# Ranks of panel 5 ahead of attention's last products, and ScalarE's share in weighting panel 6

## The diff under test

The ranks of panel 5 are formed right behind the first transposed rows, in bank 1 (block 0's second bank) and no longer in bank 5, ahead of the last block's products of attention; ScalarE copies them out between its drains of blocks 1 and 2. At the end, ScalarE multiplies panel 6's results by their weights in place, eight products, and VectorE adds them in two additions of 512 columns, where it made eight operations of 128 columns that multiply and add. The stores of panels 5 and 6 are split between the queues of SyncE and ScalarE, two row groups each.

```diff
--- before.py
+++ after.py
@@ -1409,6 +1409,7 @@
                 drain_sums(act, w, (1,))
                 if layer == 1 and not more:
                     experts.turned(act, 0)
+                    ranks_out(act, FIRST, PS[:, 1, 0:(SUB + 1) * E])
                 drain_sums(act, w, (2, 3))
                 if layer == 1 and more and w >= 1:
                     if w >= 2:
@@ -1600,6 +1601,8 @@
             w_arg = stage_sem(L + "w_arg")
             w_exp = stage_sem(L + "w_exp")
             x_ready = stage_sem(L + "x_ready")
+            last_ready = stage_sem(L + "last_ready")
+            y_weighted = stage_sem(L + "y_weighted")
             stored = stage_sem(L + "stored")
             at_cols = [None] * SLOT_GROUPS
 
@@ -1631,10 +1634,16 @@
             def y_rows(g):
                 return ysb[g // half_y][:, g % half_y]
 
-            def store(eng, c):
+            def store(eng, c, groups=range(GROUPS)):
                 xv = X[:].rearrange("p (c s) f -> p c (s f)", s=SUB)
-                for g in range(GROUPS):
+                for g in groups:
                     eng.dma_start(out_g[g][:, c, :], xv[32 * g:32 * g + 32, c, :]).then_inc(stored, 16)
+
+            def bring_back(eng, part, panels):
+                eng.wait_ge(y_sent[part], 16 * PART_TILES[part])
+                whole = ys[0:2 * N, :].rearrange("(p c n) f -> p c (n f)", p=P, c=PANELS)
+                for c in panels:
+                    eng.dma_start(yk[c // SUB][:, c % SUB], whole[:, c, :]).then_inc(y_back[c], 16)
 
             def sync(sp):
                 def load_rows(part):
@@ -1645,12 +1654,6 @@
                             max_val=sum(PART_ROWS) - P, skip_runtime_bounds_check_because="counted on the chip")
                         for s in range(tiles_of(g)):
                             sp.dma_start(xsb[:, g, s, :], xs[bass.ds(rows[s], P), :]).then_inc(xs_in[g], 16)
-
-                def results(part):
-                    sp.wait_ge(y_sent[part], 16 * PART_TILES[part])
-                    whole = ys[0:2 * N, :].rearrange("(p c n) f -> p c (n f)", p=P, c=PANELS)
-                    for c in PART_PANELS[part]:
-                        sp.dma_start(yk[c // SUB][:, c % SUB], whole[:, c, :]).then_inc(y_back[c], 16)
 
                 pad_experts(sp, 0)
                 for k in range(ROWS_KEPT):
@@ -1664,11 +1667,11 @@
                 sp.wait_ge(table_ready, 2)
                 sp.wait_ge(padded, 16 * (2 + 2 * E))
                 load_rows(1)
-                results(0)
-                results(1)
-                for c in PART_PANELS[1]:
-                    sp.wait_ge(x_ready, c + 1)
-                    store(sp, c)
+                bring_back(sp, 0, PART_PANELS[0])
+                bring_back(sp, 1, PART_PANELS[1])
+                for n, c in enumerate(PART_PANELS[1]):
+                    sp.wait_ge(last_ready, n + 1)
+                    store(sp, c, range(GROUPS // 2))
                 sp.wait_ge(stored, 16 * GROUPS * PANELS)
 
             def gpsimd(pool):
@@ -1711,6 +1714,7 @@
 
                 pe.wait_ge(acc_out, 4 * PANELS + 1)
                 turn_rows(pe, 0)
+                ranks(pe, FIRST, lambda a, b: PS[:, 1, a:b])
                 pe.wait_ge(table_ready, 1)
                 columns_of(0)
 
@@ -1747,7 +1751,7 @@
                     if u:
                         wait_y_read(pe, u)
                     else:
-                        pe.wait_ge(ranks_in, FIRST + 1)
+                        pe.wait_ge(acc_out, 4 * PANELS + 3)
                     for s in range(tiles_of(g) if g >= 0 else SUB):
                         if s == 2 and ahead >= 0:
                             if ahead == GROUPS_FIRST:
@@ -1767,8 +1771,7 @@
                     last.then_inc(y_done, 1)
 
                 pe.wait_ge(weights_low, 2)
-                pe.wait_ge(acc_out, 4 * PANELS + 3)
-                ranks(pe, FIRST, lambda a, b: PS[:, 5, a:b])
+                pe.wait_ge(ranks_in, FIRST + 1)
                 for u, g in enumerate(UNITS):
                     if u < 2:
 
@@ -1819,7 +1822,6 @@
                     cols = share_of(part)
                     nc.scalar.activation(wts[:, 1, cols], wts[:, 0, cols], ACT.Exp).then_inc(w_exp, 1)
 
-                ranks_out(act, FIRST, PS[:, 5, 0:(SUB + 1) * E])
                 for u, g in enumerate(UNITS):
                     for b in range(HB):
                         high(u, b)
@@ -1848,6 +1850,18 @@
                 act.wait_ge(x_last, 1)
                 store(act, PANELS - 1)
 
+                c = PART_PANELS[1][1]
+                act.wait_ge(y_back[c], 16)
+                for k in range(2):
+                    for s in range(SUB):
+                        y = yk[c // SUB][:, c % SUB, (2 * s + k) * F:(2 * s + k) * F + F]
+                        t = SUB * c + s
+                        last = nc.scalar.activation(y, y, ACT.Identity, scale=wts[:, 2 + k, t:t + 1])
+                    last.then_inc(y_weighted, 1)
+                for n, c in enumerate(PART_PANELS[1]):
+                    act.wait_ge(last_ready, n + 1)
+                    store(act, c, range(GROUPS // 2, GROUPS))
+
             def vector(dve, finish_last):
                 link = linker(dve, chain)
 
@@ -1910,7 +1924,7 @@
                                                               comb[:, s, e:e + 1], X[:, t, :], ALU.mult, ALU.add)
                     last.then_inc(yd_in, 1)
 
-                def combine(c):
+                def combine(c, ready):
                     dve.wait_ge(y_back[c], 16)
                     for k in range(2):
                         for s in range(SUB):
@@ -1920,7 +1934,7 @@
                                                                   ALU.mult, ALU.add)
                         if k == 0:
                             link(last)
-                    last.then_inc(x_ready, 1)
+                    last.then_inc(ready, 1)
 
                 tile_ends(dve, 0, table_link)
                 batches = {1: (0, 2), 3: (2, 4), 6: (4, 8), 9: (8, 12), 12: (12, 18)}
@@ -1961,12 +1975,20 @@
                     if g in batches:
                         destinations(*batches[g])
                     if u in A_BACK:
-                        combine(A_BACK.index(u))
+                        combine(A_BACK.index(u), x_ready)
                 combine_all(len(UNITS) - 1)
                 dve.wait_ge(yd_in, E)
                 nc.vector.sem_inc(x_last, 1)
-                for c in PART_PANELS[1]:
-                    combine(c)
+                combine(PART_PANELS[1][0], last_ready)
+                c = PART_PANELS[1][1]
+                t = slice(SUB * c, SUB * c + SUB)
+                for k in range(2):
+                    y = yk[c // SUB][:, c % SUB].rearrange("p (s k f) -> p k s f", s=SUB, k=2)[:, k]
+                    dve.wait_ge(y_weighted, k + 1)
+                    last = nc.vector.tensor_tensor(X[:, t, :], X[:, t, :], y, ALU.add)
+                    if k == 0:
+                        link(last)
+                last.then_inc(last_ready, 1)
 
             return Experts(sync, gpsimd, tensor, scalar, vector, turned, first_rows)
```

## What the kernel has to compute

```python
x = x + _L0_gnn_ref(_layernorm(x), adj, ...)
x = x + _L0_ffn_ref(_layernorm(x)[None], ...)[0]
x = x + _L1_gnn_ref(_layernorm(x), adj, ...)
...
gate_logits = x_flat @ Wg + bg + bias
topk_vals, topk_idx = jax.lax.top_k(gate_logits, TOP_K)
topk_w = jax.nn.softmax(topk_vals, axis=-1)
combine = (jax.nn.one_hot(topk_idx, NUM_EXPERTS) * topk_w[..., None]).sum(axis=1)
h = jax.nn.relu(jnp.einsum('td,edh->teh', x_flat, W1) + b1)
y = jnp.einsum('teh,ehd->ted', h, W2) + b2
out = jnp.einsum('ted,te->td', y, combine)
```

## The kernel as it stood

| | |
|---|---|
| median of 3 executions | 695.22 us (694.1 to 695.37) |
| the profiled execution's own time | 695.38 us |
| its span | 693.7 us |
| TensorE matmul busy | 615.0 us (89%) |
| VectorE busy | 566.9 us (82%) |
| ScalarE busy | 461.1 us (66%) |
| GpSimd busy | 291.6 us (42%) |
| share of the chain that ended last: TensorE, GpSimd | 37%, 7% |
| mean granted TensorE clock | 0.968 |

### Its profile

How to read it: one execution, slowest core, us unless ns; L and a number is a source line. 1 busy time by engine, 2 the same in 40 slices (tenths; PEclk the granted TensorE clock), 3 DMA queues, 4 the chain that set the end, 5 groups by cost and what they waited for, 6 DMA issues and landing times.

```text
span 693.7 us, 17229 instructions
## 1 busy us (share of the span) xinstructions
PE 615.0 (89%) x5932; PEld 529.0 (76%) x5932; DVE 566.9 (82%) x1436; ACT 461.1 (66%) x729; POOL 291.6 (42%) x411
## 2 busy tenths in 40 slices
PE   3548899999999999695999999999999999999980
PEld 2436788888888888594788888888888877788860
DVE  5889998898988987688988778797989887657494
ACT  2979888787786874358876675757667456655640
POOL 3711354344343410220031227465564527777771
PEclk9959999999999999997999999999999999999995
DMA  9977787988989800000060032013100226342445
GB/s 163 101 76 62 77 70 72 103 75 88 81 77 96 77 12 0 0 1 17 2 76 19 2 99 71 17 32 88 36 25 9 63 62 154 106 128 67 150 141 163
DMA packets 48946, 47.87 MB, mean 69 GB/s; under 512 B 7493, under 2 KB 42133, under 8 KB 48885
## 3 DMA queue, kind: packets, MB, share of 16 engines
q0 software_dynamic: 22464, 25.08, 32.0%
q1 hardware_dynamic: 25270, 20.44, 12.2%
q10 hardware_dynamic: 1152, 1.57, 0.9%
HBM read 84.74 MB, written 12.66 MB: 140 GB/s over the span
## 4 chain that ended last, share of the span: by engine, by line
PE 37%; POOL 7%; issue 5%; ACT 2%; DVE 2%; DMA 1%; DVEq 0%; ACTq 0%; POOLq 0%
PE PS L1345 31%; POOL ys L1679 7%; PE PS L1737 2%; PE PS L1763 2%; PE PS L1372 1%; ACT work L254 1%; DVE X L1919 1%; DMA V<-ys 1%; PE PS L1706 0%; ACT turned L473 0%; PE PS L492 0%; DMA ys<-work,mask 0%; PE PS L506 0%; PE PS L1757 0%; ACT work L1390 0%
## 5 line engine op out<-in xcount | busy, mean ns | idle before, releaser
L1345 PE MATMUL PS<-V,work 128*128 128x258 f16 x4048 | 455.3, 274 | 24.8 <-DVE work L1213 15.0
L1345 PEld LDWEIGHTS PS<-V,work 128*128 128x128 fp8e4 x4048 | 392.7, 98 | 85.5 <-issue 31.8
L254 ACT ACTIVATE work<-s_row,s_big 128x512 uint8<-128x512 f32 (+1 forms) x270 | 213.1, 862 | 75.1 <-DVE work L1208 65.7
L246 DVE TENSOR_SCALAR work<-s_row,neg_s 128x512 uint8<-128x512 f32 (+1 forms) x242 | 140.2, 580 | 0.0
L1208 DVE TENSOR_TENSOR work<-mask,work 128x512 uint32<-128x512 uint32 x128 | 88.7, 693 | 52.3 <-PE PS L1345 39.4
L210 POOL DMA_DIRECT2D raw<-in_adj x128 | 70.8, 557 | 108.3 <-DVE turned L219 91.0
L1230 DVE TENSOR_TENSOR work<-mask,work 128x512 uint32<-128x512 uint32 x126 | 92.0, 730 | 0.1
L1540 POOL TENSOR_TENSOR work<-work 128x258 f32<-128x258 f32 x56 | 44.9, 811 | 72.5 <-ACT work L1390 69.1
L582 POOL DMA_INDIRECT xs<-mask x56 | 62.6, 1117 | 29.1 <-issue 15.2
L1390 ACT ACTIVATE work<-PS,AC 128x258 f32<-128x258 f32 x128 | 52.0, 476 | 31.9 <-PE PS L1345 28.1
L228 ACT ACTIVATE mask<-turned 128x2048 uint16 (+2 forms) x36 | 61.6, 1714 | 8.1 <-DVE turned L219 8.1
(11 more groups left out here) (213 smaller groups left out, 569.1 us busy)
## 6 DMA issues: line engine op xcount, KB each, us to landing
raw<-in_adj POOLq DMA_DIRECT2D x128, 128.0 KB, 6.3
mask<-xs SPq DMA_DIRECT2D x70, 64.5 KB, 1.9
s_row<-s_rows SPq DMA_DIRECT2D x14, 256.0 KB, 3.8
V<-ys SPq DMA_DIRECT2D x7, 512.0 KB, 6.9
X<-in_x SPq DMA_DIRECT2D x8, 256.0 KB, 5.1
mask<-in_L_ffn_W SPq DMA_DIRECT2D x2, 1024.0 KB
out_x<-X ACTq DMA_DIRECT2D x24, 64.0 KB
xs<-raw SPq DMA_DIRECT2D x2, 516.0 KB
```

The lines of the kernel that those rows point to most:

```text
L246: last = nc.vector.tensor_scalar(gate8[j % 2][:, :, s], s1_row[:, w % 2, :], neg_s2[:, SUB * j + s:SUB * j + s + 1], float(ONE_BYTE), ALU. ...
L254: last = nc.scalar.activation(gate8[j % 2][:, :, s], s1_row[:, w % 2, :], ACT.Relu, scale=BIG, bias=s2_big[:, SUB * j + s:SUB * j + s + 1])
L1345: last = nc.tensor.matmul(acc(ib, m), lhs[:, s, ib * P:ib * P + P], V[m][:, SUB * j + s, :], start=(j == 0 and s == 0), stop=(j == PANELS ...
```

## Expected

GpSimd, not TensorE, was taken to bound the kernel where the change acts. 0.8 us forward, 0.95 lost and 0.65 back made 0.5 us faster; the likeliest time was 694.6 us against 695.22, range 693.2 to 695.8.

## Timing with the edit

The edit hardly moved the run time (-0.14%).

The changed kernel took 693.63 us (median of 22 executions, 692.43 to 694.44), the kernel before, measured beside it, 694.43 us (22 executions, 693.61 to 695.86). The ratio is 0.9986 with a 95% interval of 0.9979 to 0.9992: about 1.0 us faster (0.0014 x 694.43); the two medians themselves lie 0.80 us apart. The profiled execution took 694.06 us with a span of 692.4 us; the mean granted TensorE clock was 0.969 (before: 0.968).

A forecast was written before the change was run, and what follows sets the result against it.

The forecast's parts named there:

- GpSimd bounds the kernel, and the first send moves by 0.8 us.: From panel 5's first send on, GpSimd's indirect transfers set the pace; earlier ranks move that send about 0.8 us forward.
- The whole queue behind them moves.: GpSimd's transfers after panel 5's sends, idling only in 0.3 us gaps, all move about 0.8 us forward with them.
- ScalarE's share costs 0.95 us.: After panel 5's landing: ScalarE's eight products take 3.3 us, VectorE's last addition ends at about 5.5 instead of 4.55.
- Two queues give back 0.65 us.: Final stores: four from one queue take 1.71 us, split over two about half; 0.65 counted after ScalarE's panel 5 stores.
- The sum.: Whole kernel: 0.8 us forward, 0.95 lost, 0.65 back, so 0.5 us faster.
- The slower side: Panel 6 later or products 0.48 us each without overlap, GpSimd's start held by something else: 696.7 us; slower chance 0.11.

## Looking back

### Why the prediction was right, and where one of its steps missed

The forecast of a small gain held: 0.5 us was forecast, 1.0 us measured by the ratio. By the profiles the main cause is that GpSimd's queue of 86 indirect transfers (16 sends, 70 returns), which paces everything from attention's end to the last loads, begins 0.9 us earlier, and that TensorE, which feeds it, begins earlier with it. Holding the first send back by 6.7 us, counted from TensorE's first transposed rows and with TensorE left early, put the last transfer 7.0 us later and made the kernel 5.6 us longer than the changed one by the ratios (1.0066 against 0.9986, each to the kernel before, at 695 us). A second part, 0.6 us in the profiles, comes from the split of the last stores over two queues. The times alone don't rank the two: the ranks moved alone gave 0.9991 (0.9982 to 1.0), the new end alone 0.9999 (0.999 to 1.0008).

**GpSimd bounds the kernel, and the first send moves by 0.8 us.** Right. The first send came at 569.95 us for 570.74, and the queue's waits stayed at 0.3 us. With the ranks moved alone, the last transfer came 1.4 us earlier, counted from TensorE's first transposed rows, and the kernel took 0.9991 of the time before (0.9982 to 1.0). Of the 1.4 us, 0.9 is the start. Another 0.5 us appeared inside the queue: both kernels with late ranks had one transfer near the end that took 1.60 or 1.62 us where others take 0.96, and the four with early ranks and nothing held had none over 1.14 in the last 40 us. That isn't owed to the ranks as such: with early ranks but the first send held one transfer took 1.43 us, and with TensorE started as before one took 1.23. Each of these four began 0.34 to 0.73 us after VectorE had started to weight and add a panel (2.31 us of work), and each ended 1.96 or 1.97 us after that start. Not every transfer that began there was held: in the kernel before, one that began 0.55 us after such a start took 0.96. Why some are held wasn't tested. So this part can come or go with small shifts in time, and the interval of the times (at most 1.25 us for the ranks alone) doesn't hold all of the 1.4.

**"The whole queue behind them moves."** The outcome was so, but the step left out its condition. Only gaps of 0.3 us were seen in the queue, and they were taken for unlimited room upstream. With the send early but TensorE's first expert products started as in the kernel before (2.9 us after its first transposed rows instead of 2.0), the queue stood 1.08 us for the destinations of the third group (the rows to which its results go, computed by VectorE), and of the 0.9 us of head start 0.1 was left at that transfer. There had been some 0.28 us of room. In the changed kernel the head start passed this place, for the change also freed TensorE from a wait for ScalarE's drain and started its products 0.7 us earlier, which the prediction didn't speak of. That is read from one profile of each kernel; the times don't show it, for with TensorE started as before the kernel took 0.9986 of the time before (0.9977 to 0.9995), the same ratio as the changed kernel.

A longer hold of TensorE, until attention's last block was drained, cost more than the whole gain (1.0016, 1.0007 to 1.0025). GpSimd stood 1.78, 0.49 and 1.07 us for three groups in a row, but TensorE's granted clock was also lower there (0.78 and 0.79 over two stretches of 4 us, 1.00 in the changed kernel).

**ScalarE's share costs 0.95 us.** This is the step that failed, in size. ScalarE was to multiply panel 6's results by their weights once they had landed, and its eight products were put at 3.3 us. Panel 6 landed 1.40 us behind panel 5, as forecast, but the products took 2.45 us (686.27 to 688.72). The estimate went by four older scaled copies that took 1.64 us together, 0.41 each. Those had two operands of one value per partition (a scale and a bias); the new ones have one. Durations of both (ns: least, median, most), the old ones in the kernel before and the new ones in the changed kernel:

```profile
L473 ACT ACTIVATE turned<-X,mask x32: 466/478/493, 379.0 to 585.1; 128x127 f32<-128x127 f32 x32
L1859 ACT ACTIVATE V<-V,mask x8: 386/387/401, 686.3 to 688.3; 128x128 f32<-128x128 f32 x8
```

The eight new ones follow each other 0.295 us apart ((2.45 - 0.387) / 7). The Trainium skill, in "ScalarE: Activation LUTs", section "What ACT_TABLE_LOAD costs", says that each such operand adds about 93 ns and that neighbours overlap by about 93 ns. The traces agree: 478 - 387 = 91 ns for the operand, 387 - 295 = 92 ns of overlap. By the page's figures a product of 128 columns with one such operand lasts 280 + 0.833 x 128 = 387 ns, an estimate that the trace meets.

So the exchange was level: 4.64 us from landing to the last addition where VectorE alone took 4.54. With VectorE weighting both panels again, and the stores still split, the stretch from landing to the end was 7.42 us, within the 7.31 to 7.53 of the five profiles with ScalarE's share, and the kernel took 0.9975 of the time before (0.9964 to 0.9985). So no gain from ScalarE's products can be seen. The panel that they take over lands 1.4 us behind panel 5, and VectorE is busy with panel 5 only until 0.9 us after that.

**Two queues give back 0.65 us.** The size held, the reason in part: the forecast took 0.2 us off the saving for ScalarE's own stores of panel 5, and what was lost went elsewhere. From the last addition to the end it was 3.51 us before and 2.89 after, 0.62 less. The time to the end of the last stores' issue shrank by 0.86 us (1.74 to 0.88), which is about what the forecast counted, and 0.24 came back because the stretch from the last issue to the end grew from 1.77 to 2.01 us. ScalarE's stores of panel 5 cost nothing: they were issued at 687.21 and 687.62 while its products still ran. With ScalarE weighting but all stores in one queue the stretch from landing to the end was 8.13 us, against 8.05 before. The Trainium skill, in "DMA: Bandwidth & Descriptors", section "Issuing engines are not separate DMA queues", says that a second issuing engine saves only the time to initiate the transfers. The trace agrees: the saving is in the issue, and the landing took longer.

**The sum.** From TensorE's first transposed rows to the end, the two profiles differ by 127.28 - 125.84 = 1.44 us: 0.93 at the first send, 0.31 inside the queue, 0.52 after panel 5's landing, less 0.32 between the last transfer and that landing. The ratio says 1.0 (0.6 to 1.5). The forecast sum had been 0.5 because it charged 0.95 us for ScalarE's products where 0.1 was paid. The forecast time was 694.6 us and 693.63 was measured; 0.8 us of that distance is the kernel before, at 694.43 us over 22 executions where the forecast had started from 695.22 over three. That the time fell into a range 2.6 us wide says little about the terms. The slower side didn't come: nothing else held GpSimd's start.

### What to carry to other kernels

A queue whose gaps are all at their least is paced by itself, but that doesn't say how much room its feeders have: before counting on moving its start, follow each of its waits to when its input was ready, add the time that a transfer needs after a late input, and see which runs out first. Handing work to an idle engine pays only if that engine can begin early enough while the busy one works; look first at when the data lands. And the chain that a page shows can jump to another engine on a coincidence of 0.3 us: check whether the releaser it names was what the transfer needed. Stores at the very end are worth splitting over two issuing queues: here the issue of the last four was serial and nothing hid it.

### What the runs showed of the hardware

A transfer of GpSimd followed its input later than the queue's own rhythm suggests. After an input that came late it started 0.77 us (first group's results) and 0.88 and 0.89 us (third group's destinations) later, though between transfers in a full queue it idles 0.30 us.

Where TensorE stood idle for 1.93 us ahead of its expert products, its granted clock was 0.78 and 0.79 over two stretches of 4 us (568 to 576 us), a mean between the levels of 1.2 and 2.4 GHz, and 1.00 again behind them. Twenty-four products took 2.76 us instead of 2.19, and a start 1.6 us later became results 2.6 us later. In the run with 1.24 us of idle time in the same place the clock was 1.00 throughout.

ScalarE's queue issued two stores, at 687.21 and 687.62 us, while four of its products were still to be finished (until 688.72). Their place behind the products in the program didn't keep them from going out earlier; they waited for a semaphore of VectorE alone. The eight products took 2.45 us with these stores among them and 2.44 us without.

The first of the two loads of 512 KB landed soonest where ScalarE's 24 stores of earlier panels were out of the way: with the first send held back, 3.64 us from issue to panel 5's landing (686.24 to 689.88), against 4.07 in the changed kernel (680.80 to 684.87), whose stores were still being issued at 682.2. That the stores are the reason was not tested by itself.
